# Decay attention and the second token routing of a macaron transformer as one stage

**Profiler page.** How to read it: one execution, slowest core, us unless ns; L and a number is a source line. 1 busy time by engine, 2 the same in 40 slices (tenths; PEclk the granted TensorE clock), 3 DMA queues, 4 the chain that set the end, 5 groups by cost and what they waited for, 6 DMA issues and landing times. The chain is left out here.

```text
span 2963.0 us, 65319 instructions
## 1 busy us (share of the span) xinstructions
PE 2226.5 (75%) x16651; PEld 1783.4 (60%) x16651; DVE 2291.1 (77%) x8269; ACT 1828.6 (62%) x4872; POOL 1396.7 (47%) x1366
## 2 busy tenths in 40 slices
PE   2329993863269970388589999999999999997787
PEld 2329883653258870166357677777777777775565
DVE  5428996875439995699668888888888888887797
ACT  2215552543235542356378899999999999996564
POOL 3755774007747771255234444444444444443454
PEclk9999996985579995599789999999999999999899
DMA  4134443221144435000033333333333333331000
GB/s 163 53 88 124 128 129 96 73 81 51 62 110 130 127 109 170 17 0 0 29 82 85 81 89 89 89 89 85 85 86 84 86 87 89 89 89 44 11 21 25
DMA packets 277442, 238.97 MB, mean 81 GB/s; under 512 B 35732, under 2 KB 262868, under 8 KB 276484
## 3 DMA queue, kind: packets, MB, share of 16 engines
q1 hardware_dynamic: 254644, 196.20, 25.5%
q0 software_dynamic: 17408, 35.82, 3.8%
q10 hardware_dynamic: 5200, 4.84, 0.5%
HBM read 59.31 MB, written 44.24 MB: 35 GB/s over the span
## 5 line engine op out<-in xcount | busy, mean ns | idle before, releaser
L2171 POOL TENSOR_TENSOR p_prob<-p_prob,p_inverse 128x512 f32<-128x512 f32 x512 | 532.4, 1040 | 749.1 <-DVE p_inverse L1994 749.1
L2088 ACT ACTIVATE p_prob<-p_neg,p_neg_max 128x256 f32<-128x256 f32 x1024 | 509.6, 505 | 11.8 <-DVE p_neg_max L1988 11.8
L1998 DVE SCALAR_TENSOR_TENSOR p_probT<-p_t_ps,p_probT 128x512 f16<-128x512 f32 x512 | 353.0, 689 | 128.7 <-ACT p_probT L2094 101.3
L1988 DVE CUSTOM_DVE_ANT_0 p_neg<-p_s_ps,top_bias 128x256 f32<-128x256 f32 x1024 | 389.0, 417 | 24.1 <-PE p_s_ps L2236 15.9
L709 POOL DMA_INDIRECT rows_by_expert<-p_r_z,p_r_target x256 | 247.4, 966 | 296.7 <-DVE p_r_z L564 179.3
L896 ACT ACTIVATE p_e_hT<-p_e_h_ps,p_b 128x256 f32<-128x256 f32 x576 | 226.1, 474 | 243.3 <-PE p_e_h_ps L850 232.8
L1022 POOL DMA_INDIRECT results_by_token<-p_e_result,p_e_slot x288 | 283.7, 985 | 160.4 <-DVE p_e_result L965 83.8
L2094 ACT ACTIVATE p_probT<-p_t_ps 128x512 f16<-128x512 f32 x512 | 305.3, 596 | 83.0 <-PE p_t_ps L2245 81.9
L2245 PE MATMUL p_t_ps<-top_ident,p_prob 128*128 128x128 f32 x2048 | 310.5, 274 | 3.6 <-POOL p_prob L2171 2.3
L2235 PE MATMUL p_s_ps<-p_k_stack,p_q_stack 128*128 128x256 f16 x1024 | 254.2, 275 | 76.2 <-DMA p_k_stack<-p_qkT 53.2
L859 PE MATMUL p_e_o_ps<-p_w,p_e_hT 128*128 x2304 | 280.5, 275 | 0.0
(11 more groups left out here) (280 smaller groups left out, 5785.7 us busy)
## 6 DMA issues: line engine op xcount, KB each, us to landing
p_k_stack<-p_qkT SPq DMA_DIRECT2D x512, 128.0 KB, 2.4
p_q_stack<-p_qkT SPq DMA_DIRECT2D x512, 64.0 KB
p_e_z<-rows_by_expert SPq DMA_DIRECT2D x144, 129.0 KB
p_e_affine<-p_affine SPq DMA_DIRECT2D x144, 128.0 KB, 2.0
p_got<-results_by_token SPq DMA_DIRECT2D x64, 256.0 KB, 2.9
p_e_b<-p_b SPq DMA_DIRECT2D x144, 64.0 KB
results_by_token<-p_e_result,p_e_slot POOLq DMA_INDIRECT x288
p_r_w<-in_w SPq DMA_DIRECT2D x2, 2048.0 KB, 7.9
```

Source lines behind the costliest of these rows:

```text
L1988: ins = v.tensor_tensor_reduce(neg[k % 2][:, t, :], s_ps[k % 2][:, t, :], bias[:, t, h, :], -1.0 / SCORE_SCALE, HUGE, ALU.add, ALU.min, ne ...
L1998: v.scalar_tensor_tensor(probT[k % 2][:, 1, :, :], t_ps[k % 2][:], PROB_SCALE, probT[k % 2][:, 0, :, :], ALU.mult, ALU.subtract).then_inc( ...
L2088: ins = act.activation(prob[k % PROBS][:, t, :], neg[k % 2][:, t, :], ACT.Exp, bias=neg_max[k % 2][:, t:t + 1], scale=-1.0, accum_out=tota ...
L2171: pool.tensor_tensor(prob[k % PROBS][:], prob[k % PROBS][:], inverse[k % PROBS][:].unsqueeze(2).to_broadcast([P, SEQ_TILES, SEQ]), ALU.mult)\
```

**Old kernel.**

| what | value |
| --- | --- |
| time, median of 3 runs | 2964.42 us (2962.73 to 2967.5) |
| the profiled execution's own time | 2965.04 us |
| its span in the trace | 2963.0 us |
| busy PE / DVE / ACT / POOL | 75% / 77% / 62% / 47% |
| A0: from the end of M0 to DVE's last operation | 500 us to 640.9 us |
| M1's scatters on POOL, first start to last | 667.7 us to 831.9 us |
| first load of a block of rows by M1's experts | 838.1 us |

**Reference program.**

```python
x = x + 0.5 * moe(ln(x))          # M0: 8 experts, two per token
x = x + decay_attention(ln(x))    # A0: no softmax
x = x + 0.5 * moe(ln(x))          # M1: the same weights again
x = x + 0.5 * fp4_ffn(ln(x))      # F0
x = x + bias_attention(ln(x))     # A1
x = x + 0.5 * fp4_ffn(ln(x))      # F1

def decay_attention(x):
    q, k, v = split(x @ W_qkv.T + b_qkv, 3)
    M = where(i >= j, 0.99 ** (i - j), 0.0)
    return (q @ k.T / sqrt(128) * M) @ v        # for each sequence

def moe(x):
    logits = x @ router_w                       # 128 -> 8
    values, chosen = top_k(logits, 2)
    gates = softmax(values)
    h = gelu(x @ w1[e] + b1[e])                 # 128 -> 512, erf form
    y_e = layernorm(x + h @ w2[e] + b2[e]) * gamma[e] + beta[e]
    return sum over the two chosen e of gates * y_e
```

**Modification.**

`decay_attention` is removed, and for M1 `route_tokens` is not called any more (M0 still calls it). A new function `attend_and_route` holds the programs of both, in one block; the routing step of eight tiles is cut into pieces, and each engine's program places them between the attention groups. The arithmetic is that of before.

- All 16 groups and 8 steps are written out, without hardware loops.
- `choose` of before is cut in two: `choose` ends with the sum of the chosen experts, `place` begins when PE has counted.
- The rows to be scattered have three buffers (two before). Results of M0 come in a ring of four groups, `LANDING` (all 16 before). The transposes of routing use the bank of attention's transposes, `z_ps`, half by half; logits and counts share one bank, `small_ps`.
- The weights of the experts are loaded behind the first four groups' results, and their split in a high and a low half is spread over the steps, one expert a step.
- Buffers for later stages (`bias`, `w_up_gate`, `w_down`, `norms`) are allocated only after the merged stage.

```diff
-PHASES = ("M0", "A0", "M1", "C1", "F0", "A1", "F1")
+PHASES = ("M0", "AM", "C1", "F0", "A1", "F1")
+ROW_BUFFERS = 3
+LANDING = 4
+def attend_and_route(nc, name, x_res, ident, a, combine, w, dram_rows, scattered):
...
+        @block.sync
+            for i in range(LANDING):
+                load_results(sp, i)
...
+            sp.dma_start(w1[:], a["w1"]).then_inc(weights_loaded, 16)
+            sp.dma_start(w["w2"][:], a["w2"]).then_inc(weights_loaded, 16)
...
+            for i in range(LANDING, GROUPS):
+                load_results(sp, i)
...
+            sp.wait_ge(tail_ready, 1)
...
+        @block.vector
+            def rows_statistics(i):
+                v.wait_ge(o_free, 2 * i + 3)
+                rows_ln.statistics_part(v, rows_chain, lambda r: x_res[:, i * STEP + r, :], 0)
+                if i > 0:
+                    v.wait_ge(rows_ready, i)
+                rows_ln.statistics(v, rows_chain, None, first_part=1)
...
+            for t in range(STEPS):
+                attend(2 * t)
+                if t >= 2:
+                    choose(t - 2)
+                if t >= 1:
+                    rows_statistics(t - 1)
+                attend(2 * t + 1)
+                if t >= 2:
+                    place(t - 2)
+                keep_low_w1(t)
+            choose(STEPS - 2)
+            rows_statistics(STEPS - 1)
+            place(STEPS - 2)
+            choose(STEPS - 1)
+            place(STEPS - 1)
+            v.tensor_copy(tail[:], taken[0:1, :]).then_inc(tail_ready, 1)
+            tables()
...
+        @block.scalar
+            def keep_turned_rows(i):
+                s = i % ROW_BUFFERS
+                for half in range(2):
+                    act.wait_ge(rows_turned, i * 2 + (half + 1))
+                    act.activation(rowsT[:, half * GN:(half + 1) * GN], z_ps[:], ACT.Copy).then_inc(rowsT_ready, 1)
+                act.activation(rows[s][:, :, 1, 0:D], rows[s][:, :, 0, 0:D], ACT.Copy).then_inc(z_doubled, 1)
...
+            for t in range(STEPS):
+                attend(2 * t)
+                if t >= 1:
+                    normalise_rows(t - 1)
+                attend(2 * t + 1)
+                if t >= 1:
+                    keep_turned_rows(t - 1)
+                keep_high_w1(t)
...
+        @block.tensor
+            for t in range(STEPS):
+                attend(2 * t)
+                if t >= 2:
+                    count_before(t - 2)
+                attend(2 * t + 1)
+                if t >= 1:
+                    turn_and_route(t - 1)
+            count_before(STEPS - 2)
+            turn_and_route(STEPS - 1)
+            count_before(STEPS - 1)
...
+        @block.gpsimd
+            for i in range(STEPS):
+                s = i % ROW_BUFFERS
+                pool.wait_ge(target_ready, i + 1)
+                pool.wait_ge(z_doubled, i + 1)
+                for r in range(STEP):
+                    for k in range(TOP_K):
+                        pool.indirect_dma_start(dram_rows, bass.IndirectOffsetOnAxis(ap=target[s][:, r, k:k + 1], axis=0),
+                                                rows[s][:, r, k, :], None).then_inc(scattered[s], 16)
```

More of the change, by code:

```diff
@@ L172, in loop_and_peel @@
         body(i)
[L178 to L345, removed]
-                    pe.matmul(o_ps[:, t, :], sT[:, b, 0:P], val[:, t, :], start=True, stop=True)
-                    pe.matmul(o_ps[:, t + 1, :], sT[:, b, P:2 * P], val[:, t, :], start=True, stop=False)
-                    ins = pe.matmul(o_ps[:, t + 1, :], sT[:, b, 2 * P:3 * P], val[:, t + 1, :], start=False, stop=True)
-                ins.then_inc(o_done, 1)
[L351 to L356, removed]
-                outputs(i)
-            pe.wait_ge(loaded, 64)
-            turn(0)
-            project(0)
-            turn(1)
-            loop_and_peel(pe, 0, 3, body)
@@ L403, in sparse_buffers, with expert_weights @@
             nc.dram_tensor("results_by_token", (TOP_K * TOKENS + SPARE_TILES * P, D), F32, kind="Internal").ap())
+def expert_weights(m, routes):
+    w = {key: m.sb(key, shape, dtype) for key, shape, dtype in (
+        ("w1_high", [P, EXPERTS, CHUNKS, P], F16),
+        ("w1_low", [P, EXPERTS, CHUNKS, P], F16),
+        ("w2", [P, EXPERTS, CHUNKS, D], F32),
+        ("b1", [P, EXPERTS, CHUNKS], F32),
+        ("affine", [P, EXPERTS, 2, D], F32),
+        ("b2", [P, EXPERTS, D], F32),
+        ("expert_of", [1, EXPERTS_AHEAD + BLOCKS], I32),
+        ("row_of", [1, BLOCKS], I32))}
+    w.update(routes)
+    return w
 def moe(nc, name, x_res, ident, a, dram_rows, dram_results, routes, top, stream):
@@ L409, in moe, with attend_and_moe @@
         m = Memory(nc, stack, name)
-        w = {key: m.sb(key, shape, dtype) for key, shape, dtype in (
-            ("w1_high", [P, EXPERTS, CHUNKS, P], F16),
-            ("w1_low", [P, EXPERTS, CHUNKS, P], F16),
-            ("w2", [P, EXPERTS, CHUNKS, D], F32),
-            ("b1", [P, EXPERTS, CHUNKS], F32),
-            ("affine", [P, EXPERTS, 2, D], F32),
-            ("b2", [P, EXPERTS, D], F32),
-            ("expert_of", [1, EXPERTS_AHEAD + BLOCKS], I32),
-            ("row_of", [1, BLOCKS], I32))}
-        w.update(routes)
+        w = expert_weights(m, routes)
         scattered, returned = ([top.sem(f"{name}{key}{b}") for b in range(2)] for key in ("scattered", "returned"))
         route_tokens(nc, name + "r_", x_res, ident, a, w, dram_rows, scattered, stream)
+        run_experts(nc, name + "e_", ident, w, dram_rows, dram_results, returned)
+        return Combine(x_res, routes, dram_results)
+def attend_and_moe(nc, name, x_res, ident, a, dram_rows, dram_results, routes, top, combine):
+    with ExitStack() as stack:
+        m = Memory(nc, stack, name)
+        w = expert_weights(m, routes)
+        scattered = [top.sem(f"{name}scattered{b}") for b in range(ROW_BUFFERS)]
+        returned = [top.sem(f"{name}returned{b}") for b in range(2)]
+        attend_and_route(nc, name + "r_", x_res, ident, a, combine, w, dram_rows, scattered)
         run_experts(nc, name + "e_", ident, w, dram_rows, dram_results, returned)
@@ L2360, in _ @@
                 stream.begin(sp, x_dram, a["ident"])
-        w_up_gate = m.sb("w_up_gate", [P, 2 * INNER])
-        w_down = m.sb("w_down", [P, CHUNK_COUNT, P])
-        bias = m.sb("bias", [P, SEQ_TILES, HEADS, SEQ])
-        norms = LayerNorm(m, TILES, 1e-5)
         dram_rows, dram_results = sparse_buffers(nc)
@@ L2371, in build @@
         for n, phase in enumerate(PHASES):
-            if phase[0] == "A" and phase[1] == "0":
-                decay_attention(nc, f"p{n}_", x_res, ident, a["wqkv"], a["bqk"], a["bv"], a["decay"], combine)
+            if phase == "AM":
+                left = attend_and_moe(nc, f"p{n}_", x_res, ident, a, dram_rows, dram_results, routes, m, combine)
             if phase[0] == "M":
@@ L2376, in build @@
             if phase[0] == "C":
+                w_up_gate = m.sb("w_up_gate", [P, 2 * INNER])
+                w_down = m.sb("w_down", [P, CHUNK_COUNT, P])
+                bias = m.sb("bias", [P, SEQ_TILES, HEADS, SEQ])
+                norms = LayerNorm(m, TILES, 1e-5)
                 combine_and_prepare(nc, f"p{n}_", x_res, ident, bias, w_up_gate, w_down, norms, combine, a)
@@ L2384, in build @@
                 raw_there = True
-            combine = left if phase[0] == "M" else None
+            combine = left if phase[-1] == "M" or phase[0] == "M" else None
 def shape_constants():
```

353 lines of the change are left out of this document (added).

**Predicted.** VectorE was taken to set the merged loop's pace: seven steps, roughly 105 us, plus some 8 us setup end it near 641 + 113 = 754 us. Some 17 us saved gives 2947 us, 8 times in 10 between 2918 and 2988.

**Outcome.** The edit hardly moved the run time (+0.43%).

The changed kernel takes 2976.71 us (median; 2970.58 to 2980.15), the kernel before 2962.89 us in the same runs: the ratio is 1.0043, with a 95% interval of 1.0033 to 1.0053. The prediction was 2947 us, so the change came out on the other side. The profiled execution took 2976.62 us, its span is 2974.7 us.

A forecast was written before the change was run, and what follows sets the result against it.

The forecast's parts named there:

- the loop of eight steps: Merged attention and routing: VectorE sets the pace, and the loop ends near 641 + 113 = 754 us.
- POOL's scatters: Behind the merged loop, three steps left keep POOL busy 3 x 20.6 = 62 us, to about 816 us.
- The experts' first load: After routing: of the 192 us that routing took after attention, some 17 us are saved.
- VectorE's busy time: In the merged loop: about 9 us busy per step, and 0.7 us for the weights.
- its wait for ACT: In the merged loop: VectorE waits 3 to 4 us a step for the low half of the weights.
- gaps between chained small operations: In the merged loop: VectorE has some 2 to 3 us of gaps per step.
- setup with a late fifth group of results: In the merged stage: added once to the seven steps, some 8 us.
- The strongest way to the other side: Merged loop: PE's clock falls to 0.50 in gaps; loop ends 50 us later, time about 2997 us; no separate chance given.
- The step that failed: Stages behind the merged one, bias attention included: taken as unchanged without being written; no size given.

**Why the prediction was wrong.**

The changed kernel took 2976.71 us, 0.4% more than the kernel before, where 2947 us were forecast. The main cause of the measured outcome is where a later, untouched loop of VectorE came to stand in its program. Bias attention, which begins some 650 us after the merged stage, took 1218.5 us before and 1254.9 us after (from its first maximum over scores to its last), and that 36.4 us outweighs the 23.9 us by which it began earlier: 36.4 - 23.9 = 12.5 us at its end. With 25 idle-time memsets at the end of the merged stage, which do nothing but move VectorE's program behind them, the changed kernel takes 2941.73 us, 35.0 us less than without them and 0.7% under the kernel before (ratio 0.9929, 0.9908 to 0.9951). The same cost appears without any of the merge: 100 memsets in the kernel before, in time when VectorE is idle, made it 38 us slower (3001.3 us).

Point by point:

- *The stage itself.* The prediction had the loop of eight steps end near 754 us; VectorE's last operation in it starts at 750.9 us. It had POOL's scatters end at about 816 us; the last starts at 808.6 us. The experts' first load came 20.7 us earlier, where 17 us were forecast. Of the sum behind these times two terms held: VectorE's busy time between 500 us and the end of attention or of the loop rose from 117.7 to 183.6 us, 66 us where at most 68 were put in (9.7 us in each of seven steps), and its wait for ACT took 22.8 us over eight steps, 2.9 us a step where 3 to 4 were put in. Two others did not, and there the good end is partly luck: gaps between chained small operations were put at 2 to 3 us a step, 14 to 21 us, and setup with a late fifth group of results at 8 us, while VectorE's waits for PE, which the sum leaves out, rose from 6.4 to 25.8 us. VectorE stood idle 45 us more than before in that stretch; the waits for ACT and the longer ones for PE account for 42 of them, and it waited no longer for the results of the first experts than before (18.1 us against 18.3). With the later loop moved out of the way the whole kernel takes 2941.7 us, near the 2947 us that was forecast.
- *The strongest way to the other side* was PE's clock falling in the gaps and the loop ending 50 us later. The granted clock did fall, to 0.78 and 0.67 in two stretches of the steps, against 0.84 in the stretch of attention that was read (0.99 and 1.00 in its two neighbours), and VectorE waited 19 us more for PE, though no run shows how much of that the clock made; but the loop ended 2 to 3 us earlier than forecast, not 50 us later. The slower time did not come from there.
- *The step that failed* is the one that was not written: the sum took the saving in the changed stage as the saving of the kernel, as if all stages behind it kept their length; bias attention grew by 36.4 us. The change writes 16 groups and 8 steps out in full, which puts the start of bias attention's loop 487 instructions further on in VectorE's program, and the prediction gave that no price.

How the cost arises, as far as the runs show it: bias attention's loop is one hardware loop (the same instructions run again after a jump back) of 344 instructions on VectorE. In the changed kernel, at each turn of it, VectorE stood still for about 2.4 us ahead of the first operation (29.4 us in 12 passes) and again for 1.7 us ahead of the second (22.4 us in 13), with no engine or transfer named as the releaser, while the packets of the instruction queue rose from 69 to 131 in 1040 us, with six packets in the 7 us around one turn where three pass without the waits. VectorE waited 17.6 us less for ACT in those 1040 us, so 34 of the 51.8 us remain there, and 36.4 us over the whole of bias attention. Moving VectorE's program by 24 instructions (25 memsets) removes both the waits and the extra packets; moving it by 99 in the kernel before creates both waits, and by 214 the first of them, at 18 us for the whole kernel.

The Trainium skill, "Runtime: NRT & Kernel Launch", section "Instruction fetch mechanics", says that a taken branch whose target isn't in the current window of two fetched pages forces a fetch before execution can go on. The waits at the loop's turn agree with that rule. The same section gives the page as 16 KiB, 256 instructions; the starts measured here speak against it.

Suppose that the waits come when the 344 instructions touch one block more than they need to. Counted in instructions of VectorE's program, the loop starts at 2647 in the kernel before and at 3158 in the changed kernel with 25 memsets (no waits), and at 3134 in the changed kernel, 2861 with 215 and 2746 with 100 memsets in the kernel before (waits). With blocks of 256 the loop would have to touch three of them, that is start in the last 87 places of a block, and modulo 256 the three starts with waits (62, 45 and 186) don't fit in 87 places in a row. Modulo 128 they are 62, 45 and 58, and the two without 87 and 86; there the 87 places that touch a fourth block can hold the three and leave out the two. Blocks of 64 fit as well; 128 is the size of one packet of the queue, 8192 bytes at 64 bytes an instruction. Which blocks the engine keeps, and that the extra packets are VectorE's own, is not labelled in the trace and stays an inference; what the runs show is that moving VectorE's program alone switches the waits and the extra packets on and off.

**What to carry to other kernels.**

A change that makes an engine's program longer or shorter moves every hardware loop behind it, and here one such loop cost 36 us by that, so compare the stages behind the change too, one by one, before the total is explained by the changed stage: a gain of 24 us and a loss of 36 us cancelled in part. Look for idle time that the profile puts down to "issue" (it shows nothing that was waited for) ahead of the first operations of each pass of a loop, and for more packets in the instruction queue; where they are, a few cheap operations in idle time ahead of the loop can be worth more than the change under study, as 25 memsets were here: 35 us, against the 22 us that the merge gains once they are in.

**What the runs showed of the hardware that was not expected.**

25 memsets in VectorE's idle time made a kernel of 2977 us faster by 35 us, and 100 made one of 2963 us slower by 38 us, with the same work besides and the maxima of bias attention at the same median duration (418 and 419 ns). A single turn of a hardware loop of 344 instructions held VectorE up for up to 2.7 us ahead of its first operation and up to 1.9 us more shortly behind it; net of shorter waits for ACT, bias attention's 16 groups took 17 us longer with the first wait alone and 36 to 37 us longer with both. Whether it did depended on where the loop starts in VectorE's program. Blocks of 128 instructions, 8192 bytes (one packet of the instruction queue: 1.07 MB in 131 packets is 8.2 KB each), fit the five starts that were run, blocks of 256 do not, and blocks of 64 are not ruled out.
